# A flow convolution in three reduced-precision products, with a new order of ScalarE's work in a slot

## The chip, the cores and the metric

The kernel runs on one core of one Trainium2 chip. The metric is the device time of one execution, in microseconds. A profiled execution also leaves a trace: for each engine, when each instruction began, how long it took, and what ended the idle time before it. The engines are TensorE (PE, and PEld for its weight loads), VectorE (DVE), ScalarE (ACT), GpSimd (POOL) and SyncE (SP), which issues most transfers.

## What is computed

The input is x, 4 images of 64 channels and 256 x 256 pixels. From the channel mean come four terrain features per pixel; a hidden layer and a second layer make 8 logits of them. Three rounds refine them, then two maps of the result weigh a 3x3 convolution of x:

```python
cur = flow_pref_logits
for _ in range(3):
    w = jax.nn.softmax(cur, axis=1)
    u = jnp.concatenate([w, flow_pref_logits], axis=1)
    d = lrelu(bn_eval(conv(u, fuc_w1, fuc_b1, pad=1), bn2_g, bn2_b))
    cur = cur + conv(d, fuc_w2, fuc_b2)
final_fw = jax.nn.softmax(cur, axis=1)
convergence = jax.nn.sigmoid(calculate_inflow(final_fw))
entropy = -jnp.sum(final_fw * jnp.log(final_fw + 1e-08), axis=1, keepdims=True) / math.log(8.0)
gully, ridge = jnp.split(conv(x, carver_w, carver_b, pad=1), 2, axis=1)
fused = conv(jnp.concatenate([x, convergence * gully, entropy * ridge], axis=1), fusion_w, fusion_b)
return x + fused
```

The "flow convolution" below is the 3x3 `conv(u, fuc_w1, ...)`, split into a part on the logits, made once, and a part on the softmax, made in each round.

## The kernel before

An image is cut into 16 blocks of 16 rows, 64 blocks in all, and a block's main convolution into 8 tiles of two rows (512 pixels). The program is one list of slots, written out by hand; each engine walks the same list, and semaphores tie the engines together. A slot s holds one main tile of one block and, for later blocks, parts of the flow stages; `CONV_AT`, `SOFT_AT`, `MAIN_AT` and so on say at which slot of a block each stage stands. Blocks follow each other by eight slots, so the pattern repeats with s modulo 8. The first main tile is in slot 69; the slots before it run only flow stages, and the last slots only main tiles.

TensorE in a slot: `conv` (the flow convolution, `CP`), `turn` (four transposes of the next slot's softmax or logit rows into `TP`, from tiles that GpSimd's `rows` lays out after halo transfers), `turn_back` (transposes of `KT` into `OP`), one small product or transpose in `HP`, `main` (one product `PX` and 14 products `PP` over x), and in three of eight slots `second_layers` (products into `HP`).

ScalarE in a slot: `KT` (reads `HP`), in six of eight slots three copies `XL`, `XH`, `XS` of a piece of the next x block (lanes 64 to 127), `SZ` (a copy of half of `PX`, for VectorE's sum), `WT` (a copy of `TP`, the moving operand of the next slot's flow convolution), then the readers of `HP` (`FT`, `HD`), `LC` (the logit part of the convolution, in two of eight slots) or the leaky ReLU on `D`, and the exponential `E`.

VectorE in a slot: `T` and `PX` on the main sums, the softmax's sum and reciprocal (`SM`, `MX`), `D` (reads `CP`), `LE` or `CUR` (read `OP`), `XO` (adds `PX` and `SZ` into the output), the softmax's maximum and difference (`MX`, `E`), and pieces of the maps (`IN`, `LN`, `MP`).

The flow convolution is one product in f32: `K1` (L210) against `WT` (L242), both f32. In f32r a tile is held for TensorE's reduced-precision product; x is already kept so, as a high part `XH` and a low part `XL`, and `main` uses them. `CP` and `TP` are one bank each, so `conv` waits until `CP` was read (`cp_read`) and `turn` until `TP` was read (`wt_made`).

Of the kernel before, what the change touches and what calls it, by code (L numbers as in the profile page):

```python
# [7 lines left out]
f32 = mybir.dt.float32  # L8
f32r = mybir.dt.float32r
ACT = mybir.ActivationFunctionType  # L10
ALU = mybir.AluOpType
AXX = mybir.AxisListType.X

P = 128
C = 64
# [4 lines left out]
BANK = 512  # L20
# [166 lines left out]
def program(nc, B, x, vec, tfp1, w2p, mask, fuc1, fuc2, carver, wfgr, wfx, ident, ce, out):  # L187
# [3 lines left out]
    with ctx:  # L191
        def sb(name, shape, dt=f32):
            return ctx.enter_context(nc.sbuf_tensor(name, shape, dt))
# [4 lines left out]
        def sem(name):  # L198
            return ctx.enter_context(nc.semaphore(name))
# [7 lines left out]
        ID = sb("ID", [P, P])  # L207
        T1 = sb("T1", [QPX * PARTS, 4, P], f32r)
        W2P = sb("W2P", [P, 4 * FL])
        K1 = sb("K1", [P, 2, P])  # L210
        K2 = sb("K2", [P, 4 * FL])
        GB = sb("GB", [P, 4])
        EPS = sb("EPS", [P, 1])
# [25 lines left out]
        HW = sb("HW", [P, 2, 2, CR * FL])  # L239
        CUR = sb("CUR", [P, 4, 2, CR * FL])  # L240
        LC = sb("LC", [P, 8, BANK])
        WT = sb("WT", [P, 2, BANK])  # L242
        D = sb("D", [P, 4, BANK])
        E = sb("E", [P, 2, 2, CR * FL])
        MX = sb("MX", [P, 2, 2 * CR])
# [21 lines left out]
        W1 = CBf[0:QPX * PARTS, 768:768 + 3 * C]  # L267
        MK = CBf[0:QPX * PARTS, 1024:1024 + 2 * 4 * P].rearrange("p (h k m) -> p h k m", h=2, k=4)
        MT = CBf[0:QPX * PARTS, 2048:2048 + 4 * P].rearrange("p (k m) -> p k m", k=4)
        LCf = LC[:].rearrange("p g n -> p (g n)")  # L270
        XCS = [XC[:]] + [LCf[:, k * CCH * W:(k + 1) * CCH * W].rearrange("p (c w) -> p c w", w=W) for k in range(2)]

# [24 lines left out]
        rows_done = {x: sem(f"rows{x}") for x in ("lw", 0, 1, 2, 3)}  # L297
        turned = sem("turned")
        wt_made = sem("wt_made")
        conv_made = sem("conv_made")  # L300
        cp_read = sem("cp_read")
        d_made = sem("d_made")
# [228 lines left out]
        def _(pool):  # L531
# [7 lines left out]
            for k in range(2):  # L539
# [2 lines left out]
                c.step(nc.gpsimd.tensor_tensor(GB[:, 2 * k + 1:2 * k + 2], b, GB[:, 2 * k:2 * k + 1], ALU.mult))  # L542
                c.step(nc.gpsimd.tensor_tensor(GB[:, 2 * k + 1:2 * k + 2], GB[:, 2 * k + 1:2 * k + 2], beta, ALU.add))

            w1, w1h, w1l = (W1[:, n * C:n * C + C] for n in range(3))
            for n in (32, 16, 8, 4, 2):
                c.step(nc.gpsimd.tensor_tensor(W1R[:, :, 0:n], W1R[:, :, 0:n], W1R[:, :, n:2 * n], ALU.add))
# [128 lines left out]
        @block.scalar  # L676
        def _(act):
            for dst, src in [(VEC[:], vec), (ID[:], ident), (MK, mask), (CW, carver), (WF, wfgr), (WFX, wfx),
                             (W2P[:], w2p), (K1[:], fuc1), (K2[:], fuc2)]:
                act.dma_start(dst, src).then_inc(weights_loaded, 16)  # L680
            for q in range(QPX * PARTS // 4):
                act.dma_start(W1R[4 * q:4 * q + 4].rearrange("p o r -> p (o r)"), tfp1).then_inc(weights_loaded, 16)
# [68 lines left out]
            for s in S.slots():  # L751
                if s - 1 in S.group:
                    read_group(s - 1)
                piece = S.piece_at(s)
                if piece is not None:
                    b, q = piece
                    if q % 3 == 0:
                        act.wait_ge(x_loaded[q // 3], x_count[b, q // 3])
                    if b > 0:
                        act.wait_ge(sums_made, (b - 1) * TPB + PIECE_FREE[q] + 1)  # L760
                    lines = slice(q * PSL, q * PSL + PSL)
                    above = max(1, q * PSL)
                    nc.scalar.activation(XL[C:P, lines], XF[:, lines], ACT.Copy).then_inc(hi_made, 1)  # L763
                    nc.scalar.activation(XH[C:P, above - 1:q * PSL + PSL - 1], XF[:, above:q * PSL + PSL],  # L764
                                         ACT.Copy).then_inc(hi_made, 1)
                    low = slice(max(2, q * PSL), q * PSL + PSL)
                    nc.scalar.activation(XS[C:P, low.start - 2:low.stop - 2], XF[:, low, 1:1 + W],  # L767
                                         ACT.Copy).then_inc(hi_made, 1)
                m = S.tile_at(s - 1)
                if m is not None:  # L770
                    act.wait_ge(summed, m + 1)
                    if m >= 2:
                        act.wait_ge(done, m - 1)
                    nc.scalar.activation(SU[:, m % 2], PX[m % 2][C:P, :], ACT.Copy).then_inc(upper_read, 1)  # L774
                if s + 1 in S.conv:
                    n = S.conv_no[S.conv[s + 1]]
                    act.wait_ge(turned, n)
                    if n > 2:
                        act.wait_ge(conv_made, n - 2)
                    nc.scalar.activation(WT[:, n % 2], TP[:], ACT.Copy).then_inc(wt_made, 1)  # L780
                if s in S.hp:
                    read_hp(s)
                b = S.block_at(s, MAPS_AT + 1)
                if b is not None:
                    act.wait_ge(inflow_made, b + 1)
                    nc.scalar.activation(IN[:, 3], IN[:, 0], ACT.Exp, scale=-1.0).then_inc(decay_made, 1)
                if s in S.conv:
                    kind, b, g = S.conv[s]
                    n = S.conv_no[kind, b, g]
                    if kind == "lc":  # L790
                        act.wait_ge(conv_made, n)
                        if b >= 4:
                            act.wait_ge(cp_read, S.conv_no[2, b - 4, g])
                        else:
                            act.wait_ge(mean_made, 1)
                        nc.scalar.activation(LC[:, (2 * b + g) % 8], CP[:], ACT.Identity, bias=GB[:, 3:4],  # L796
                                             scale=GB[:, 2:3]).then_inc(cp_read, 1)
                    else:
                        rn = S.round_no[kind, b, g]
                        act.wait_ge(cp_read, n)  # L800
                        nc.scalar.activation(D[:, rn % 4], D[:, rn % 4], ACT.Prelu, alpha=0.2).then_inc(d_made, 1)  # L801
                if s in S.soft:
                    n = S.soft_no[S.soft[s]]
                    act.wait_ge(exp_in, n)
                    nc.scalar.activation(E[:, n % 2], E[:, n % 2], ACT.Exp).then_inc(exp_out, 1)
                b = S.block_at(s, MAPS_AT)
                if b is not None:
                    act.wait_ge(rows_done[3], b + 2)
                    if b > 0:
                        act.wait_ge(mp_made, b)  # L810
                    nc.scalar.activation(by_pixel(LN[:]), own(3, b), ACT.Ln, bias=EPS[:]).then_inc(ln_done, 1)
                b = S.block_at(s, TERRAIN_AT)
                if b is not None:
                    j = b % BPI
                    act.wait_ge(feats_done, 2 * (b // BPI) + (1 if j < UNIT_ROWS[0][1] // CR else 2))
                    if b >= 2:
                        act.wait_ge(hp_made, S.hp_no["features", b - 2])
                    for col in range(2):
                        f = FEAT[:, :, col, j * CR:(j + 1) * CR]
                        dst = FP[:, b % 2].rearrange("p (h c) s -> p h c s", c=2)[:, :, col]  # L820
                        src = shifted(f, [[1, CR], [2 * H, 4]])
                        for dup in range(2):
                            got = nc.scalar.activation(dst[:, :, 8 * dup:8 * dup + 4].bitcast(f32r), src, ACT.Copy)
                        got.then_inc(feat_hi, 1)
                k = S.band_at(s, 9)
                if k is not None:
                    slope(k)

        @block.vector
        def _(dve):  # L830
# [54 lines left out]
            for s in S.slots():  # L885
# [25 lines left out]
                if s in S.conv and S.conv[s][0] != "lc":  # L911
# [4 lines left out]
                    if rn > 4:  # L916
                        dve.wait_ge(hp_made, taken_by[rn - 4])
                    nc.vector.scalar_tensor_tensor(D[:, rn % 4], CP[:], GB[:, 2:3], LC[:, (2 * b + g) % 8], ALU.mult,  # L918
                                                   ALU.add).then_inc(cp_read, 1)

                b = S.block_at(s, LOGITS_AT)
                if b is not None:
                    op_written(s)
# [76 lines left out]
        def _(pe):  # L1000
# [45 lines left out]
            def conv(s):  # L1046
                tile = S.conv.get(s)
                if tile is None:
                    return
                n = S.conv_no[tile]  # L1050
                pe.wait_ge(wt_made, n)
                if n > 1:
                    pe.wait_ge(cp_read, n - 1)
                nc.tensor.matmul(CP[:], K1[:, 1 if tile[0] == "lc" else 0, :], WT[:, n % 2], start=True,  # L1054
                                 stop=True).then_inc(conv_made, 1)

            def second_layers(s):

# [28 lines left out]
            def turn(s):  # L1087
                tile = S.conv.get(s)
                if tile is None:
                    return  # L1090
                kind, b, g = tile
                n = S.conv_no[tile]
                if n > 1:
                    pe.wait_ge(wt_made, n - 1)
                x_ = "lw" if kind == "lc" else kind
                pe.wait_ge(rows_done[x_], b + 1 + g)
                for w in range(4):
                    row = g * (CR // 2) + 2 * w
                    src = tile_of(x_)[:, b % 2, row:row + 4].rearrange("p h c k -> p (h c k)")
                    last = nc.tensor.transpose(TP[:, w * P:w * P + P], src, ID[:])  # L1100
                last.then_inc(turned, 1)
# [106 lines left out]
```

## Time and profile before

| what | value |
|---|---|
| time, median of 3 runs (lowest to highest) | 3202.48 us (3200.68 to 3206.9) |
| the profiled execution: its time, its span | 3195.51 us, 3193.7 us |
| TensorE busy, instructions | 2992.8 us (94%), 13658 |
| VectorE busy | 2266.4 us (71%) |
| ScalarE busy | 2327.0 us (73%) |
| GpSimd busy | 2217.4 us (69%) |
| flow convolution on TensorE (L1054) | 1024 records, 555.3 us |
| granted clock of TensorE, whole span | 0.988 |

The span runs from the first to the last instruction. Busy shares are averages over three parts: loading and the flow stages alone (to 321 us), all stages together (to 3070 us), and main tiles alone. Matmuls are pipelined, so the duration of one record is longer than the distance from its start to the next one's; costs on TensorE are read from starts.

### The profile page before, as it was taken

The numbers are of one execution on the slowest core, as the hardware profiler recorded it, in microseconds if no ns is written. First come the engines' busy times: TensorE is split into PE (matmuls) and PEld (weight loads), VectorE is DVE, ScalarE is ACT, GpSimd is POOL, SyncE is SP. The second block draws the span as 40 slices with busy tenths as digits, with TensorE's granted clock in tenths as the row PEclk, the third lists the DMA queues.
The fourth block names the chain that finished last, engine by engine and source line by source line (L and its number), as shares of the span: only waits on it lengthen the run. The fifth ranks groups of instructions, "written<-read, shape, count | busy, mean of one in ns | idle before, by whom it ended". The sixth has DMA issues, their size and how long they took to land.

```text
span 3193.7 us, 46844 instructions
## 1 busy us (share of the span) xinstructions
PE 2992.8 (94%) x13658; PEld 2061.4 (65%) x13658; DVE 2266.4 (71%) x3933; ACT 2327.0 (73%) x3951; POOL 2217.4 (69%) x3264
## 2 busy tenths in 40 slices
PE   1677999999999999999999999999999999999998
PEld 1334666666666666666666666666666666666676
DVE  5134777777777777777777777777777777777776
ACT  1356777778778777777777787777778777877664
POOL 3646777777777778677777777777776566656664
PEclk9799999999999999999999999999999999999999
DMA  5313555555555555555555555555554544554565
GB/s 152 104 52 90 132 135 131 124 131 137 136 120 135 137 130 127 134 131 137 132 130 124 132 137 140 123 133 131 131 116 101 121 102 110 116 117 106 115 140 108
DMA packets 282444, 394.35 MB, mean 123 GB/s; under 512 B 32416, under 2 KB 257296, under 8 KB 257520
## 3 DMA queue, kind: packets, MB, share of 16 engines
q1 hardware_dynamic: 280800, 388.82, 52.3%
q8 instruction: 113, 1.85, 0.3%
q10 hardware_dynamic: 1392, 2.55, 0.3%
q14 instruction: 139, 1.14, 0.1%
HBM read 278.84 MB, written 69.21 MB: 109 GB/s over the span
## 4 chain that ended last, share of the span: by engine, by line
PE 67%; ACT 11%; POOL 9%; issue 5%; DVE 3%; DMA 2%; SPq 2%; ACTq 0%; POOLq 0%; DVEq 0%
PE PP L1118 25%; PE CP L1054 10%; PE PP L1120 8%; PE TP L1100 5%; PE HP L1068 4%; PE PX L1112 3%; PE PP L1122 3%; PE PP L1121 3%; POOL XL L651 2%; ACT XS L767 2%; ACT XL L763 2%; PE HP L1064 1%; ACT SZ L774 1%; PE OP L1084 1%; ACT XH L764 1%
## 5 line engine op out<-in xcount | busy, mean ns | idle before, releaser
L1118 PE MATMUL PP<-XL,WA 128*128 128x512 f32 x4608 | 1167.1, 398 | 0.0
L1118 PEld LDWEIGHTS PP<-XL,WA 128*128 128x128 f32 x4608 | 874.7, 190 | 197.4 <-issue 1.0
L651 POOL TENSOR_TENSOR XL<-XO,XH 64x774 fp32r<-64x774 f32 x384 | 710.7, 1851 | 30.8
L623 POOL TENSOR_TENSOR E<-E,MX 128x256 f32<-128x256 f32 x256 | 162.3, 634 | 713.6 <-DVE MX L909 712.9
L1054 PE MATMUL CP<-WT,K 128*128 128x512 f32 x1024 | 555.3, 624 | 29.0 <-ACT LC L796 22.7
L896 DVE SCALAR_TENSOR_TENSOR T<-PP,cbias,CB 128x512 f32<-128x512 f32 x512 | 380.7, 744 | 273.7 <-PE PP L1122 273.0
L955 DVE TENSOR_TENSOR XO<-PX,SZ 64x512 f32<-64x512 f32 x512 | 350.2, 684 | 264.2 <-ACT SZ L774 258.3
L774 ACT ACTIVATE SZ<-PX 64x512 f32<-64x512 f32 x512 | 304.7, 595 | 296.6 <-DVE PX L899 289.6
L1120 PE MATMUL PP<-XH,WB 128*128 128x512 f32 x1536 | 444.5, 397 | 0.0
L899 DVE SCALAR_TENSOR_TENSOR PX<-PX,VEC,T 128x512 f32<-128x512 f32 x512 | 388.6, 759 | 18.1
L780 ACT ACTIVATE WT<-TP 128x512 f32<-128x512 f32 x512 | 306.3, 598 | 69.8 <-PE TP L1100 58.2
L1120 PEld LDWEIGHTS PP<-XH,WB 128*128 128x128 f32 x1536 | 290.9, 189 | 70.6
L649 POOL CAST XH<-XO 64x774 fp32r<-64x774 f32 x384 | 316.8, 825 | 27.3 <-PE PP L1122 25.7
L1100 PEld LDWEIGHTS TP<-ID,WW 128*128 128x128 f32 x1536 | 192.1, 142 | 221.3 <-issue 220.6
L763 ACT ACTIVATE XL<-XO 64x774 fp32r<-64x774 f32 x384 | 326.2, 849 | 9.7
L1054 PEld LDWEIGHTS CP<-WT,K 128*128 128x128 f32 x1024 | 171.8, 189 | 245.0 <-issue 211.0
L918 DVE SCALAR_TENSOR_TENSOR D<-CP,GB,LC 128x512 f32<-128x512 f32 x384 | 264.7, 689 | 79.2 <-PE CP L1054 78.1
L654 POOL CAST XS<-XO 64x768 fp32r<-64x768 f32 (+1 forms) x384 | 315.4, 821 | 0.0
L764 ACT ACTIVATE XH<-XO 64x774 fp32r<-64x774 f32 (+1 forms) x384 | 305.7, 796 | 0.0
L739 ACT ACTIVATE KT<-HP,VEC 128x512 f32<-128x512 f32 (+1 forms) x194 | 132.9, 685 | 225.6 <-PE HP L1068 180.9
L767 ACT ACTIVATE XS<-XO 64x768 fp32r<-64x768 f32 (+1 forms) x384 | 290.5, 756 | 0.0
L801 ACT ACTIVATE D<-D 128x512 f32<-128x512 f32 x384 | 241.1, 628 | 10.8 <-DVE D L918 2.4
(150 smaller groups left out, 4476.0 us busy)
## 6 DMA issues: line engine op xcount, KB each, us to landing
CB<-ce_maps SPq DMA_DIRECT2D x256, 512.0 KB, 6.6
XO<-in_x SPq DMA_DIRECT2D x120, 576.0 KB, 5.8
out<-XO SPq DMA_DIRECT2D x128, 512.0 KB, 4.4
XC<-in_x SPq DMA_DIRECT2D x112, 512.0 KB, 3.9
HW<-E SPq DMA_DIRECT2D x512, 56.0 KB, 1.9
HW<-E SPq DMA_DIRECT2D x512, 7.5 KB, 2.0
HL<-LE SPq DMA_DIRECT2D x128, 56.0 KB, 1.9
LC<-in_x SPq DMA_DIRECT2D x5, 1024.0 KB, 15.5
```

The source lines that it names most:

```text
L651: nc.gpsimd.tensor_tensor(XL[0:C, lines], XF[:, lines], XH[0:C, lines].bitcast(f32), ALU.subtract).then_inc(lo_made, 1)
L763: nc.scalar.activation(XL[C:P, lines], XF[:, lines], ACT.Copy).then_inc(hi_made, 1)
L764: nc.scalar.activation(XH[C:P, above - 1:q * PSL + PSL - 1], XF[:, above:q * PSL + PSL], ACT.Copy).then_inc(hi_made, 1)
L767: nc.scalar.activation(XS[C:P, low.start - 2:low.stop - 2], XF[:, low, 1:1 + W], ACT.Copy).then_inc(hi_made, 1)
L774: nc.scalar.activation(SU[:, m % 2], PX[m % 2][C:P, :], ACT.Copy).then_inc(upper_read, 1)
L896: nc.vector.scalar_tensor_tensor(T[:], PP[m % 2][:], cbias[:], maps, ALU.add, ALU.mult).then_inc(scaled, 1)
L899: nc.vector.scalar_tensor_tensor(PX[m % 2][:], PX[m % 2][:], VEC[:, 6:7], T[:], ALU.add, ALU.add).then_inc(summed, 1)
L955: nc.vector.tensor_tensor(dst, PX[m % 2][0:C, :], SU[:, m % 2], ALU.add).then_inc(done, 1)
L1054: nc.tensor.matmul(CP[:], K1[:, 1 if tile[0] == "lc" else 0, :], WT[:, n % 2], start=True, stop=True).then_inc(conv_made, 1)
L1100: last = nc.tensor.transpose(TP[:, w * P:w * P + P], src, ID[:])
L1118: nc.tensor.matmul(acc[:], WA[:, tap], XL[:, o + dr:o + dr + 2, dc:dc + W], start=(tap == 0), stop=False)
L1120: nc.tensor.matmul(acc[:], WB[:, dc], XH[:, o:o + 2, dc:dc + W], start=False, stop=False)
```

## The change

`K1` and `WT` become f32r, that is, high parts. Two new tiles hold what is left, `K1L` and `WL`. The convolution is three products into the same bank: high weights by high rows, low weights by high rows, high weights by low rows. GpSimd makes `K1` and `K1L` once at the start, from weights that now land in a part of `CB` that is free then. `WL` is made by VectorE in each slot with a convolution, after `D` and before `LE`, `CUR` and `XO`; it reads `TP` and `WT`, and so waits for `WT`. TensorE's `turn` also waits for `WL`. On ScalarE, `WT` moves up behind `XL`, then comes `SZ`, and `XH` and `XS` come behind these two. A scratch buffer for transfers is halved in size.

```diff
-        K1 = sb("K1", [P, 2, P])
+        K1 = sb("K1", [P, 2, P], f32r)
+        K1L = sb("K1L", [P, 2, P], f32r)
-        WT = sb("WT", [P, 2, BANK])
+        WT = sb("WT", [P, 2, BANK], f32r)
+        WL = sb("WL", [P, 2, BANK], f32r)
+        K1F = CBf[:, 2560:2560 + 2 * P].rearrange("p (v m) -> p v m", v=2)
...
+            c.step(nc.gpsimd.tensor_copy(K1[:], K1F))
+            c.step(nc.gpsimd.tensor_tensor(K1L[:], K1F, K1[:].bitcast(f32), ALU.subtract))
...
                     nc.scalar.activation(XL[C:P, lines], XF[:, lines], ACT.Copy).then_inc(hi_made, 1)
-                    nc.scalar.activation(XH[C:P, above - 1:q * PSL + PSL - 1], XF[:, above:q * PSL + PSL],
-                                         ACT.Copy).then_inc(hi_made, 1)
-                    low = slice(max(2, q * PSL), q * PSL + PSL)
-                    nc.scalar.activation(XS[C:P, low.start - 2:low.stop - 2], XF[:, low, 1:1 + W],
-                                         ACT.Copy).then_inc(hi_made, 1)
+                if s + 1 in S.conv:
+                    n = S.conv_no[S.conv[s + 1]]
+                    act.wait_ge(turned, n)
+                    if n > 2:
+                        act.wait_ge(conv_made, n - 2)
+                    nc.scalar.activation(WT[:, n % 2], TP[:], ACT.Copy).then_inc(wt_made, 1)
                 m = S.tile_at(s - 1)
                 if m is not None:
                     act.wait_ge(summed, m + 1)
                     if m >= 2:
                         act.wait_ge(done, m - 1)
                     nc.scalar.activation(SU[:, m % 2], PX[m % 2][C:P, :], ACT.Copy).then_inc(upper_read, 1)
-                if s + 1 in S.conv:
-                    n = S.conv_no[S.conv[s + 1]]
-                    act.wait_ge(turned, n)
-                    if n > 2:
-                        act.wait_ge(conv_made, n - 2)
-                    nc.scalar.activation(WT[:, n % 2], TP[:], ACT.Copy).then_inc(wt_made, 1)
+                if piece is not None:
+                    above = max(1, q * PSL)
+                    nc.scalar.activation(XH[C:P, above - 1:q * PSL + PSL - 1], XF[:, above:q * PSL + PSL],
+                                         ACT.Copy).then_inc(hi_made, 1)
+                    low = slice(max(2, q * PSL), q * PSL + PSL)
+                    nc.scalar.activation(XS[C:P, low.start - 2:low.stop - 2], XF[:, low, 1:1 + W],
+                                         ACT.Copy).then_inc(hi_made, 1)
...
+                if s + 1 in S.conv:
+                    n = S.conv_no[S.conv[s + 1]]
+                    dve.wait_ge(wt_made, n)
+                    if n > 2:
+                        dve.wait_ge(conv_made, n - 2)
+                    nc.vector.tensor_tensor(WL[:, n % 2], TP[:], WT[:, n % 2].bitcast(f32), ALU.subtract).then_inc(wl_made, 1)
...
-                nc.tensor.matmul(CP[:], K1[:, 1 if tile[0] == "lc" else 0, :], WT[:, n % 2], start=True,
-                                 stop=True).then_inc(conv_made, 1)
+                nc.tensor.matmul(CP[:], K1[:, part], WT[:, n % 2], start=True, stop=False)
+                nc.tensor.matmul(CP[:], K1L[:, part], WT[:, n % 2], start=False, stop=False)
+                pe.wait_ge(wl_made, n)
+                nc.tensor.matmul(CP[:], K1[:, part], WL[:, n % 2], start=False, stop=True).then_inc(conv_made, 1)
...
                 if n > 1:
                     pe.wait_ge(wt_made, n - 1)
+                    pe.wait_ge(wl_made, n - 1)
...
-    nc = bacc.Bacc("TRN2", target_bir_lowering=False, num_devices=1)
+    nc = bacc.Bacc("TRN2", target_bir_lowering=False, num_devices=1, dynamic_dma_scratch_size=8192)
```

## Rows read from the trace of the kernel before

**Rows 1.** Busy time by stretch: us, then PE, PEld, DVE, ACT, POOL (instructions); PEclk. Second: L1122.

```profile
321.00:3070.00 2749.00, 2702.74 (x12428) 1876.80 (x12427) 2064.05 (x3582) 2129.29 (x3601) 1983.39 (x2916) 1.00 0.55 126
...
321.00:3070.00 2749.00, 189.79 (x481) 90.37 (x481) 1.00 0.55 126
```

**Rows 2.** Waits, 400 to 3000 us: engine, tile, line, releaser: us, times, longest.

```profile
DVE T L896 <- PE PP L1122: 241.1, 268, 3.0
DVE XO L955 <- ACT SZ L774: 221.7, 276, 2.0
ACT SZ L774 <- DVE PX L899: 219.6, 184, 2.7
...
PE OP L1084 <- ACT KT L739: 11.4, 7, 1.8
...
PE CP L1054 <- ACT LC L796: 8.9, 54, 0.5
```

**Rows 3.** Timeline of TensorE, 1845 to 1853 us: start, length, instruction.

```profile
1845.02 1.02 PE L1054 MATMUL CP<-WT,K 128*128 128x512 f32 x2
1845.88 0.60 PE L1100 MATMUL TP<-ID,WW 128*128 128x128 f32 x4
...
1846.79 2.29 PE L1118 MATMUL PP<-XL,WA 128*128 128x512 f32 x9
1848.92 0.87 PE L1120 MATMUL PP<-XH,WB 128*128 128x512 f32 x3
...
1851.16 1.12 PE L1054 MATMUL CP<-WT,K 128*128 128x512 f32 x2
1852.13 0.60 PE L1100 MATMUL TP<-ID,WW 128*128 128x128 f32 x4
...
1856.66 1.02 PE L1054 MATMUL CP<-WT,K 128*128 128x512 f32 x2
```

**Rows 4.** Groups by line, whole span: busy us, mean ns; idle before, releaser.

```profile
L918 DVE SCALAR_TENSOR_TENSOR D<-CP,GB,LC 128x512 f32<-128x512 f32 x384 | 264.7, 689 | 79.2 <-PE CP L1054 78.1
```

**Rows 5.** Timeline of ScalarE in the slot of 1851 us.

```profile
1851.28 0.68 ACT L739 ACTIVATE KT<-HP,VEC 64x512 f32<-64x512 f32 x1 [0.60 <-PE HP L1068]
1851.99 0.85 ACT L763 ACTIVATE XL<-XO 64x774 fp32r<-64x774 f32 x1
1852.74 0.83 ACT L764 ACTIVATE XH<-XO 64x774 fp32r<-64x774 f32 x1
...
1854.34 0.60 ACT L774 ACTIVATE SZ<-PX 64x512 f32<-64x512 f32 x1
1854.96 0.60 ACT L780 ACTIVATE WT<-TP 128x512 f32<-128x512 f32 x1
```

**Rows 6.** Timeline of VectorE in the same slot.

```profile
1853.15 0.42 DVE L945 TENSOR_TENSOR CUR<-OP,LW 128x256 f32<-128x256 f32 x1
1854.96 0.68 DVE L955 TENSOR_TENSOR XO<-PX,SZ 64x512 f32<-64x512 f32 x1 [1.39 <-ACT SZ L774]
```

**Rows 7.** Waits of SyncE's queue, whole span.

```profile
SPq L448 <- ACT XL L763: 18.8, 46, 0.5
```

**Rows 8.** Timelines of ScalarE and TensorE at 1839 us.

```profile
1839.22 0.78 ACT L796 ACTIVATE LC<-CP,GB 128x512 f32<-128x512 f32 x1
...
1840.15 1.10 PE L1054 MATMUL CP<-WT,K 128*128 128x512 f32 x2 [0.16 <-ACT LC L796]
```

**Rows 9.** Timelines of ScalarE and TensorE at 1860 us.

```profile
1860.50 0.77 ACT L708 ACTIVATE HD<-HP,GB 128x512 f32<-128x512 f32 x1
...
1861.77 1.06 PE L1064 MATMUL HP<-HD,W2P 128*32 128x512 f32 x8
```

**Rows 10.** Groups by line: a GpSimd product of 128x256.

```profile
L623 POOL TENSOR_TENSOR E<-E,MX 128x256 f32<-128x256 f32 x256 | 162.3, 634 | 713.6 <-DVE MX L909 712.9
```

**Rows 11.** Timeline of TensorE at 204 us, before the first main tile.

```profile
204.53 1.91 PE L1054 MATMUL CP<-WT,K 128*128 128x512 f32 x2
206.23 1.06 PE L1100 MATMUL TP<-ID,LW 128*128 128x128 f32 x4
```

More of the change, by code:

```diff
@@ L299, in program @@
         wt_made = sem("wt_made")
+        wl_made = sem("wl_made")
         conv_made = sem("conv_made")
@@ L678, in _ @@
             for dst, src in [(VEC[:], vec), (ID[:], ident), (MK, mask), (CW, carver), (WF, wfgr), (WFX, wfx),
-                             (W2P[:], w2p), (K1[:], fuc1), (K2[:], fuc2)]:
+                             (W2P[:], w2p), (K1F, fuc1), (K2[:], fuc2)]:
                 act.dma_start(dst, src).then_inc(weights_loaded, 16)
@@ L761, in _ @@
                     lines = slice(q * PSL, q * PSL + PSL)
-                    above = max(1, q * PSL)
                     nc.scalar.activation(XL[C:P, lines], XF[:, lines], ACT.Copy).then_inc(hi_made, 1)
-                    nc.scalar.activation(XH[C:P, above - 1:q * PSL + PSL - 1], XF[:, above:q * PSL + PSL],
-                                         ACT.Copy).then_inc(hi_made, 1)
-                    low = slice(max(2, q * PSL), q * PSL + PSL)
-                    nc.scalar.activation(XS[C:P, low.start - 2:low.stop - 2], XF[:, low, 1:1 + W],
-                                         ACT.Copy).then_inc(hi_made, 1)
+                if s + 1 in S.conv:
[4 more added lines that the diff above has]
+                    nc.scalar.activation(WT[:, n % 2], TP[:], ACT.Copy).then_inc(wt_made, 1)
                 m = S.tile_at(s - 1)
@@ L1050, in conv @@
                 n = S.conv_no[tile]
+                part = 1 if tile[0] == "lc" else 0
                 pe.wait_ge(wt_made, n)
```

## The prediction

> **What bounds the kernel now.** I read the views from the outside in: busy time of the stretch in which everything runs, then who waits for whom, then one slot instruction by instruction. Between 321 and 3070 us each engine works on all parts of the kernel. There TensorE is busy 2702.74 of 2749 us, 98.3%, at a granted clock of 1.00 (the 2.4 GHz level), while VectorE (2064.05), ScalarE (2129.29) and GpSimd (1983.39) have a quarter of their time free [rows 1]. The stretch holds 481 main tiles, one for each slot, so a slot lasts 2749/481 = 5.72 us, and idle TensorE is 46/481 = 0.10 us of it [rows 1]. The waits say the same: from 400 to 3000 us VectorE waits 241.1 us for main sums of TensorE, and TensorE waits for others only in small sums: 11.4 us for KT, 8.9 us for LC [rows 2]. So a microsecond taken off TensorE is worth nearly a microsecond, until one of these small waits grows. VectorE has 2064.05/481 = 4.29 us of work in a slot of 5.72 and 1.43 free; of that 241.1/455 = 0.53 is the wait for TensorE and 221.7/455 = 0.49 the wait of XO for ScalarE's SZ (455 = 2600/5.72 slots) [rows 1, 2].
>
> **TensorE's part.** Every residue of the slot number modulo 8 has a flow convolution, so each of the 481 slots has one. It is an f32 product now, which shows as two matmul records. From its first start to the start of the next transposes it takes 1845.88 - 1845.02 = 0.86 us where it follows main sums, and 1852.13 - 1851.16 = 0.97 where it follows a second layer (3 slots of 8) [rows 3]. The three new products have the shape and type of the main sums, of which nine take 1848.92 - 1846.79 = 2.13, 0.237 each [rows 3]; three are 0.71. Each of the nine loads weights of its own beside the matmuls, as the three will. So 0.15 is saved in a slot, 481 x 0.15 = 72 us. Where the 0.97 also falls to 0.71, another 180 x 0.11 = 20 us goes; I take none of it, since I can't see what the 0.11 is. Bounds 72 and 92. The first product waits for WT as before; the third waits for WL, and behind that wait stand this slot's transposes, the turn back, the main sums and the second layer.
>
> The rows give three reduced products 0.71 against 0.86, not 3/4 of it. The Trainium skill (FP8 and Floating Point Precision, TensorE Precision Notes) says that a true FP32 product makes four passes, high and low parts of both operands with each other; dropping one of four would leave 0.645, an estimate from that page, and save 481 x 0.215 = 103 us. The measured 0.237 of one reduced product is nearer to this kernel's case, so the sum keeps 0.15.
>
> **VectorE's part.** WL adds one tensor_tensor of 128x512 that reads PSUM, 0.69 us by D's row [rows 4]: 512 of them are 353 us more VectorE, 4.98 us in a slot. D is the nearest row: as many elements, one operand in PSUM and one in SBUF, so I take its 0.69, and see no reason for a large error to either side. What covers it is VectorE's free 1.43. If only the 0.53 before the main sums could take it in, a slot would grow by 0.69 - 0.53 = 0.16. I think most of it goes elsewhere, into the wait for SZ, because of ScalarE's new order. One slot shows it. Now KT starts at 1851.28, XL at 1851.99, two more x copies follow, SZ starts at 1854.34 and WT at 1854.96 [rows 5]; VectorE has done CUR at 1853.57 and then stands still for 1.39 us until SZ is there, so XO starts at 1854.96 [rows 6]. After the change WT takes the place behind XL (1852.74; the transposes, begun at 1852.13 and 0.60 long, are done at 1852.73 [rows 3]) and ends at 1853.34, SZ runs from there to 1853.96, and WL from 1853.36 to 1854.05; CUR (0.42) and XO follow, XO at about 1854.5, 0.46 earlier than now in spite of WL. TensorE wants WL only in the next slot, after 1856.66 + 0.47 (two products) - 0.15, so 2.9 us later. In slots with no such wait VectorE gets later by 0.69, at worst where a softmax and the maps fall together, but it starts most slots idle, and XO is not wanted before the main tile after next.
>
> **ScalarE's part.** Its work is the same. Moved behind WT and SZ are XH and XS, some 1.22 us later in each slot with a piece (SZ to WT is 0.62, twice) [rows 5]. Readers of XH and XS: main sums three or more slots on, and SyncE, which waits for the copies before it loads the next x and now loses 18.8 us there in 46 waits of at most 0.5 [rows 7]; behind that wait are halo and map transfers, but x is read four slots later, so I cost it at nothing. Without that cover it would cost the 1.22 in two slots of a block. Three places are tight:
> LC. It ends ScalarE's slot of KT, three x copies, SZ, WT and HD; there TensorE already waits, and the convolution begins 0.93 after LC began [rows 8]. The chain keeps its length, so one slot of eight gains nothing: 60 blocks x 0.15 = 9 us back.
> HD before the logits: HD begins at 1860.50, the logits' product at 1861.77, 0.5 after HD's end [rows 9]. In that slot (no KT) XL ends some 0.9 us in and the transposes at 0.71 + 0.60 = 1.3, so WT, now behind XL, waits 0.4, with the x copies and HD behind it. The 0.5 is just used up, and I take 0.05 in each of 60 blocks, 3 us (bounds 0 and 24).
> Bands. Around the seven band changes slots are bound by GpSimd or by ScalarE's table loads, as the waits for KT show [rows 2]; I take 6 slots a band that gain nothing, 42 x 0.15 = 6 us (bounds 3 and 20).
>
> **Ends.** GpSimd splits K1 in two more steps at the start, on the chain that sets the first slot: at most 0.63 us each by the 128x256 row [rows 10], +1. Before slot 69 lie 512 - 481 = 31 convolutions. Where TensorE runs at its lower level the pair takes 206.23 - 204.53 = 1.70 [rows 11], and three products would take 3 x 2 x 0.237 = 1.42, -0.28; where LE or CUR of the softmax chain now stands behind WT and WL it comes up to 0.60 + 0.69 = 1.29 later, some 20 times on the way in. Bounds -9 and +26. The convolutions get shorter in the same slots, and a late LE or CUR counts only where it is the last thing waited for, so I take +3. After 3070 us no convolution runs. The smaller scratch buffer has no row of its own: the profile's transfers are all of one kind, issued by SyncE and ScalarE, and I take 0.
>
> **Sum.** -72 + 9 + 3 + 6 + 1 + 3 = -50 us. The profiled execution took 3195.5 us (span 3193.7 and 1.8 around it), which gives 3145.5; the median of the three runs shown stands 7.0 us above it, so I predict 3202.5 - 50 = 3152.5, rounded to 3152.
>
> **Rivals.**
> Larger gain: the 0.97 falls too and the tight places stay loose, 92 us less, 3110; or an f32 product is four equal parts of which one is dropped, so that 0.86 becomes 0.645 and 103 us go, 3100. The second is what the four-pass rule of the Trainium skill named above comes to. For this case speaks that TensorE has little other idle time; against it LC, and the 0.237. Chance 0.07.
> Eaten up on ScalarE: SZ already waits 219.6 us for VectorE in 184 places [rows 2]. SZ now stands before XH, XS, HD, D and LC; when VectorE comes later by 0.69, ScalarE's whole tail does, and HD or D is late for the second layer at a slot's end. If 0.3 us of it reach TensorE in four slots of eight, that is 1.2 us in a block, against the saving of 8 x 0.15: nothing is left, 3190 to 3209. Against it: in the slot walked above VectorE becomes earlier. Chance 0.14, half of it below 3196.
> Slower: VectorE becomes the bound. WL stands in order before XO, CUR and the softmax and waits for WT, which waits for the transposes, which wait for GpSimd's rows, which wait for VectorE's softmax: a ring. If WL does not fill the wait for SZ but comes on top of it, only the 0.53 can take it in, and each slot grows by 0.16: 481 x 0.16 = 77 us, 3280. It decides there: VectorE's work plus waits that can't be used, above 5.72 in a slot. To this case I also count that reduced products don't run at 0.237 with these operands, for which no row speaks. Chance 0.15.
> The forecast, 3110 to 3180: 0.64.
>
> **How the numbers follow.** A change of 0.2% (6.4 us) is about what a measurement of this kernel can tell from none. Faster: 0.64 + 0.07 + half of 0.14 within reach, 0.06, = 0.77; same 0.08; slower 0.15. The range goes from 3105 (all of 92 us, and a little) to 3215, which takes in the case eaten up and leaves out the slower ring and the largest gain, 0.2 together.
>
> **What would show it.** Right: three convolution records 0.24 apart in each slot; XO's wait for SZ (221.7) nearly gone; VectorE's busy time up by 350 us and its wait for main sums smaller, not gone; TensorE's busy time lower and its share still 97 to 98%; the wait for LC up by about 9 us. Wrong: a TensorE wait at the third product for WL, a wait for HD, D or XO of some tenths in every block, or WL taking much more than 0.69.

## The result, and the profile after

| | before | after |
|---|---|---|
| time, median of 5 runs (lowest to highest) | 3202.88 us (3200.68 to 3206.9) | 3185.59 us (3182.4 to 3187.68) |
| ratio, 95% interval | | 0.9943 [0.9933, 0.9954] |
| the profiled execution: its time, its span | 3195.51, 3193.7 | 3186.82, 3184.9 |
| flow convolution on TensorE, its start to the next instruction's start without idle time, mean of the 468 among the main tiles | 0.914 us | 0.772 us |

The kernel is 17 us faster where I predicted 50: the direction is right, and two thirds of the gain are missing. The two profiled executions lie only 8.7 us apart, because that of before stands 7.4 below its median and that of after 1.2 above; what follows compares traces, so it has to explain 8.7.

The page after, parts 1 and 4 (busy time; the chain of work that ended last, followed back from the last instruction, by engine):

```profile
PE 2933.6 (92%) x14170; PEld 2165.2 (68%) x14170; DVE 2544.3 (80%) x4445; ACT 2410.7 (76%) x3951; POOL 2222.1 (70%) x3266
...
PE 50%; POOL 22%; ACT 10%; DVE 7%; issue 7%; DMA 2%; SPq 2%; ACTq 0%; POOLq 0%; DVEq 0%
```

TensorE's share of the chain fell from 67% to 50%, and GpSimd's, of which the prediction hardly speaks, rose from 9% to 22%. The busy time of the main stretch, in the columns of [rows 1]:

```profile
321.00:3070.00 2749.00, 2655.24 (x12968) 1977.98 (x12968) 2328.45 (x4072) 2222.27 (x3624) 2003.70 (x2937) 0.99 0.55 127
```

TensorE is idle for 94 us of it, where it was 46. Which waits these are says the view of the waits, 400 to 3000 us, as in [rows 2]:

```profile
DVE WL L934 <- ACT WT L775: 158.5, 168, 2.5
DVE T L904 <- PE PP L1141: 143.1, 242, 2.4
ACT SZ L781 <- DVE PX L907: 40.2, 67, 3.0
PE CP L1070 <- ACT LC L804: 35.3, 59, 1.5
PE TP L1119 <- POOL LW L597: 21.1, 35, 1.9
PE HP L1082 <- ACT HD L715: 14.6, 6, 2.7
PE OP L1102 <- ACT KT L746: 9.1, 7, 1.4
```

VectorE is what was forecast: its wait for the main sums shrinks from 241.1 to 143.1, XO's wait for SZ (221.7) is gone from the list, and the new wait of WL for WT took its place. TensorE's own waits are not: LC 8.9 has become 35.3, GpSimd's logit rows (LW) 9.7 have become 21.1, HD 2.2 has become 14.6. Two of these stand in the same view of before:

```profile
PE TP L1100 <- POOL LW L590: 9.7, 11, 1.7
...
PE HP L1064 <- ACT HD L708: 2.2, 4, 1.3
```

All of TensorE's waits in this view together went from 41.5 to 87.5 us, 46 more. From the first main tile's start to the last one's it is 2868.9 us before (313.5 to 3182.4) and 2850.2 after (323.4 to 3173.6). Worked out from all starts in that stretch, TensorE is idle for 52.9 us before and 99.3 after, its 468 convolutions take 427.9 and 361.3, and everything else 2388.1 and 2389.6. So 67 us are saved on the convolutions; 46 of them go in waits, 1.5 in the rest, and 10 in a first main tile that starts later. That leaves the 8.8 by which the span is shorter.

By slots, the median distance from the end of one slot's main products to the next one's end, between the starting slots and the last ones (worked out from the timelines; the last column is the experiment e7_three below):

| slot mod 8 | before | after | e7_three |
|---|---|---|---|
| 0 | 6.89 | 6.78 | 6.72 |
| 1 | 5.06 | 4.94 | 4.90 |
| 2 | 5.08 | **5.42** | 4.84 |
| 3 | 6.66 | 6.50 | 6.50 |
| 4 | 5.19 | **5.44** | 4.63 |
| 5 | 5.04 | 4.87 | 4.89 |
| 6 | 6.57 | 6.39 | 6.51 |
| 7 | 5.02 | 4.87 | 4.87 |
| sum | 45.51 | 45.21 | 43.86 |

Six slots of eight gain 0.11 to 0.18 each. Slot 2 loses 0.34 and slot 4 loses 0.25: the first waits for LW, the second for LC. The medians leave out the few long slots at band changes. By means slot 0 goes from 6.92 to 7.27 and slot 6 from 6.92 to 6.56, and the sum from 46.30 to 46.00: the same 0.30, so the band changes move from one slot to another and cost no more in all than before.

**Slot 4, LC.** ScalarE's slot that ends with LC, before (the LC that ends it is in [rows 8], at 1839.22), and then after:

```profile
1834.38 0.69 ACT L739 ACTIVATE KT<-HP,VEC 128x512 f32<-128x512 f32 x1 [2.15 <-PE HP L1068]
1835.10 0.85 ACT L763 ACTIVATE XL<-XO 64x774 fp32r<-64x774 f32 x1
1835.85 0.83 ACT L764 ACTIVATE XH<-XO 64x774 fp32r<-64x774 f32 x1
1836.59 0.83 ACT L767 ACTIVATE XS<-XO 64x768 fp32r<-64x768 f32 x1
1837.45 0.60 ACT L774 ACTIVATE SZ<-PX 64x512 f32<-64x512 f32 x1
1838.07 0.60 ACT L780 ACTIVATE WT<-TP 128x512 f32<-128x512 f32 x1
1838.56 0.77 ACT L708 ACTIVATE HD<-HP,GB 128x512 f32<-128x512 f32 x1
```

```profile
1838.34 0.69 ACT L746 ACTIVATE KT<-HP,VEC 128x512 f32<-128x512 f32 x1 [2.33 <-PE HP L1086]
1839.05 0.85 ACT L769 ACTIVATE XL<-XO 64x774 fp32r<-64x774 f32 x1
1839.92 0.60 ACT L775 ACTIVATE WT<-TP 128x512 fp32r<-128x512 f32 x1
1840.54 0.60 ACT L781 ACTIVATE SZ<-PX 64x512 f32<-64x512 f32 x1
1841.16 0.85 ACT L784 ACTIVATE XH<-XO 64x774 fp32r<-64x774 f32 x1
1841.92 0.83 ACT L787 ACTIVATE XS<-XO 64x768 fp32r<-64x768 f32 x1
1842.78 0.78 ACT L715 ACTIVATE HD<-HP,GB 128x512 f32<-128x512 f32 x1
1843.45 0.77 ACT L804 ACTIVATE LC<-CP,GB 128x512 f32<-128x512 f32 x1
```

The same eight instructions, none of which waits, take 1839.22 - 1834.38 = 4.84 us from KT to LC before and 1843.45 - 1838.34 = 5.11 after. The lengths differ by 0.02 at most; the distances differ by more. XH begins 0.75 after XL, which is 0.85 long: it starts 0.10 before XL ends. WT begins 0.87 after XL. In these two slots a start ahead of the other's end stands where both instructions take the same lanes to the same lanes (XL, XH and XS all take lanes 0 to 63 to 64 to 127; WT, HD, LC and KT all lanes straight; SZ takes 64 to 127 to 0 to 63). The old order has three changes of kind between KT and LC, the new one five: KT-XL, XL-WT, WT-SZ, SZ-XH, XS-HD. Two overlaps are lost by it, XL with XH and WT with HD. On TensorE this and the faster products make the convolution wait 0.59 us for LC, where it waited 0.16 [rows 8]; three products follow, 0.30, 0.24 and 0.23 apart:

```profile
1844.37 0.47 PE L1070 MATMUL CP<-WT,K 128*128 128x512 f32 x1 [0.59 <-ACT LC L804]
1844.67 0.40 PE L1071 MATMUL CP<-WT,K1L 128*128 128x512 f32 x1
1844.91 0.39 PE L1073 MATMUL CP<-WL,K 128*128 128x512 f32 x1
1845.14 0.60 PE L1119 MATMUL TP<-ID,WW 128*128 128x128 f32 x4
```

**Slot 2, LW.** GpSimd from the softmax's normalisation to the end of the logit rows, with what TensorE does next, before and then after:

```profile
1813.65 0.64 POOL L623 TENSOR_TENSOR E<-E,MX 128x256 f32<-128x256 f32 x1 [3.33 <-DVE MX L909]
...
1828.62 0.21 POOL L590 COPY LW<-LW 128x32 f32<-128x32 f32 x1
...
1828.98 0.52 PE L1100 MATMUL TP<-ID,LW 128*128 128x128 f32 x3
```

```profile
1817.64 0.63 POOL L630 TENSOR_TENSOR E<-E,MX 128x256 f32<-128x256 f32 x1 [3.22 <-DVE MX L917]
...
1821.70 1.27 POOL L604 TENSOR_TENSOR XC<-XC 128x512 f32<-128x512 f32 x1
...
1827.30 0.73 POOL L613 TENSOR_TENSOR PART<-XC 128x256 f32<-128x256 f32 x1
...
1832.60 0.21 POOL L597 COPY LW<-LW 128x32 f32<-128x32 f32 x1
...
1832.95 0.41 PE L1119 MATMUL TP<-ID,LW 128*128 128x128 f32 x2 [0.39 <-POOL LW L597]
```

Through this stretch GpSimd goes from one instruction to the next without a pause: 1832.81 - 1817.64 = 15.17 us of work. Before it was 15.18 (1813.65 to 1828.83), with TensorE just behind it. The softmax comes out of TensorE's slots, so the chain starts as early as before in a slot, but TensorE now gets through slots 7, 0 and 1 faster and stands at its end. L604 and L613 are sums over channels for a later band; they stand in the chain in some slots only.

**HD at band changes.** The six HD waits, 14.6 us together, come once at a band change (2.15 to 2.71 us each) and not in each block. One of them in the timelines of VectorE, ScalarE and TensorE after:

```profile
2045.89 1.55 DVE L880 RECIPROCAL SX<-TX 128x224 f32<-128x224 f32 x1
...
2048.88 0.76 DVE L907 SCALAR_TENSOR_TENSOR PX<-PX,VEC,T 128x512 f32<-128x512 f32 x1
...
2049.67 0.59 ACT L781 ACTIVATE SZ<-PX 64x512 f32<-64x512 f32 x1 [1.99 <-DVE PX L907]
...
2051.89 0.78 ACT L715 ACTIVATE HD<-HP,GB 128x512 f32<-128x512 f32 x1
...
2052.72 1.10 PE L1082 MATMUL HP<-HD,W2P 128*32 128x512 f32 x8 [2.15 <-ACT HD L715]
```

VectorE makes the terrain features of the new band first, so its PX is late; SZ waits 1.99 us for it, and all that stands behind SZ waits with it. SZ waited there before too (1.20 us in this block, at 2047.80), but HD then began 1.12 us after SZ, with only WT between them; after the change XH and XS stand between, and it begins 2.22 after.

### The profile page after: what moved, and what is told of

Its sections match the earlier page's. It is cut to its first block, busy times and chain, and to the rows that moved or that the text cites. A ratio compares the mean times of both kernels' runs of the same rounds, so it can differ in the third digit from the quotient of the medians.

```text
span 3184.9 us, 48892 instructions
## 1 busy us (share of the span) xinstructions
PE 2933.6 (92%) x14170; PEld 2165.2 (68%) x14170; DVE 2544.3 (80%) x4445; ACT 2410.7 (76%) x3951; POOL 2222.1 (70%) x3266
## 4 chain that ended last, share of the span: by engine, by line
PE 50%; POOL 22%; ACT 10%; DVE 7%; issue 7%; DMA 2%; SPq 2%; ACTq 0%; POOLq 0%; DVEq 0%
PE PP L1137 19%; POOL XL L658 7%; PE PP L1139 6%; PE TP L1119 4%; PE HP L1086 4%; POOL XH L656 3%; POOL XS L661 3%; PE CP L1070 3%; PE PX L1131 3%; PE PP L1141 2%; PE PP L1140 2%; PE CP L1071 2%; PE CP L1073 2%; POOL XC L604 2%; DVE PX L907 2%
## 5 line engine op out<-in xcount | busy, mean ns | idle before, releaser
L934 DVE TENSOR_TENSOR WL<-TP,WT 128x512 fp32r<-128x512 f32 x512 | 350.6, 685 | 225.6 <-ACT WT L775 225.3
L775 ACT ACTIVATE WT<-TP 128x512 fp32r<-128x512 f32 x512 | 306.0, 598 | 227.8 <-PE TP L1119 223.3
L656 POOL CAST XH<-XO 64x774 fp32r<-64x774 f32 x384 | 316.8, 825 | 28.0 <-PE PP L1141 26.4
L784 ACT ACTIVATE XH<-XO 64x774 fp32r<-64x774 f32 (+1 forms) x384 | 312.7, 814 | 9.3
L661 POOL CAST XS<-XO 64x768 fp32r<-64x768 f32 (+1 forms) x384 | 308.2, 803 | 0.0
L1070 PE MATMUL CP<-WT,K 128*128 128x512 f32 x512 | 232.0, 453 | 54.7 <-ACT LC L804 51.5
L1070 PEld LDWEIGHTS CP<-WT,K 128*128 128x128 f32 x512 | 97.2, 190 | 262.9 <-issue 243.9
```

Source lines behind the costliest of these rows:

```text
L656: nc.gpsimd.tensor_copy(XH[0:C, lines], XF[:, lines]).then_inc(lo_made, 1)
L661: nc.gpsimd.tensor_copy(XS[0:C, low.start - 2:low.stop - 2], XF[:, low, 0:W]).then_inc(lo_made, 1)
L934: nc.vector.tensor_tensor(WL[:, n % 2], TP[:], WT[:, n % 2].bitcast(f32), ALU.subtract).then_inc(wl_made, 1)
L1070: nc.tensor.matmul(CP[:], K1[:, part], WT[:, n % 2], start=True, stop=False)
```

## The experiments

My theory after reading: the products save what was forecast, and three fixed places (LC, the logit rows, HD at bands) and the start give most of it back. Rivals: VectorE's WL eats the gain; or ScalarE's new order alone costs it; or the saving itself is smaller where other work surrounds it.

**One part alone: the order, e1_order.** The kernel before, with the change's edit of ScalarE only (shortened here; it is the part of the diff above on ScalarE):

```diff
                     nc.scalar.activation(XL[C:P, lines], ...)
+                WT[:, n % 2] <- TP        (with its waits)
                 SU[:, m % 2] <- PX        (SZ, with its waits)
+                XH, XS <- XF
-                WT[:, n % 2] <- TP
```

> The kernel before with ScalarE's new order alone: one f32 product, no WL. Theory (the order itself makes ScalarE's chain in the slot with KT, three x copies, SZ, WT, HD and LC longer, by the 0.27 us that the changed kernel shows between KT and LC): TensorE's wait for LC at the convolution rises from 0.16 to about 0.43 us in some 57 blocks, 8.9 to 24 us, and HD comes late for the logits in the band blocks (about 10 us): 3215 to 3230 us. Rival (the wait for LC grew only since TensorE got faster and VectorE later): wait for LC stays at 9 us and the time at 3203 us, within 5.

3210.86 us, ratio 1.0015 [1.0005, 1.0024]. TensorE's waits in the view of 400 to 3000 us begin with these two:

```profile
PE CP L1055 <- ACT LC L797: 25.2, 57, 1.1
PE HP L1065 <- ACT HD L708: 11.1, 6, 2.1
```

The convolution is the old one here, and LC (8.9 before) and HD (2.2) already wait as expected. So 16 of LC's 26 us more come from the order; the other 10, by difference, come with the products. The time itself rose less than these waits: it lies below the 3215 to 3230 expected, and above the rival's 3208. By itself the order is worth slightly less than nothing.

**The other part alone: the products, e2_products.** The changed kernel with ScalarE's old order (the diff above the other way round).

> The changed kernel with ScalarE's old order (XL, XH, XS, SZ, WT): three products and WL. Theory: the wait for LC is 0.16 + 0.15 = 0.31 us a block (18 us), but WL has to wait for WT until about 5.5 us into a slot with KT, so XO and the softmax come 1 to 2 us later and TensorE waits for VectorE's XO or WL: 3190 to 3230 us. Rival (VectorE has room enough, the order is only a loss): 3165 to 3180 us, faster than the changed kernel.

3560.42 us, ratio 1.1105 [1.109, 1.112]: neither. Its chain by engine, and two of its waits (400 to 3400 us):

```profile
DVE 34%; ACT 28%; issue 22%; PE 8%; POOL 5%; DMA 2%; SPq 1%; ACTq 1%; DVEq 0%; POOLq 0%
```

```profile
DVE WL L933 <- ACT WT L787: 627.1, 337, 5.3
...
ACT SZ L781 <- DVE PX L906: 365.2, 241, 4.1
```

TensorE holds 8% of the chain, VectorE and ScalarE hold it by turns: WL waits for WT, WT stands behind SZ, SZ waits for VectorE's PX, and VectorE's PX stands behind the last slot's WL. This is the ring of the slower rival, at more than four times its price. The new order, with WT ahead of SZ and of two x copies, opens it (no run moves WT past SZ alone). So the order that costs 0.15% alone is the condition for the products to be of use.

**LC moved up, e3_lc_up.** The changed kernel, LC directly behind WT (the lines of LC shortened):

```diff
                     nc.scalar.activation(WT[:, n % 2], TP[:], ACT.Copy)
+                if s in S.conv and S.conv[s][0] == "lc":
+                    nc.scalar.activation(LC[:, (2 * b + g) % 8], CP[:], ...)   (with its waits)
                 m = S.tile_at(s - 1)
...
-                    if kind == "lc":
-                        nc.scalar.activation(LC[:, (2 * b + g) % 8], CP[:], ...)
```

> The changed kernel with LC right behind WT instead of at the end of ScalarE's slot. Theory (the end of LC alone sets the start of the next convolution in one slot of eight): wait for LC from 35 to under 3 us, time 3186 - 30 = 3155 us, within 8. Rival (that slot is as much bound by GpSimd or VectorE, the wait comes back under another name): 3175 to 3190 us.

3153.53 us, ratio 0.9834 [0.9819, 0.9848]: 32 us below the changed kernel, as expected. The wait for LC is out of the view; KT (9.1) shows 14.0 and the softmax rows (6.7) 13.9.

**WL left out, e4_no_wl.** The changed kernel without VectorE's new operation and the waits on it; the third product is made again from the low weights:

```diff
-                pe.wait_ge(wl_made, n)
-                nc.tensor.matmul(CP[:], K1[:, part], WL[:, n % 2], start=False, stop=True)
+                nc.tensor.matmul(CP[:], K1L[:, part], WT[:, n % 2], start=False, stop=True)
...
-                    nc.vector.tensor_tensor(WL[:, n % 2], TP[:], WT[:, n % 2].bitcast(f32), ALU.subtract)
```

> The changed kernel without WL: VectorE doesn't make it, and the third product takes K1L and WT once more, so TensorE has the same three products and the low part of the rows is left out of the convolution. Theory (WL is mostly covered; what is lost is lost on ScalarE's order and GpSimd's chain): wait for LC stays at 33 to 36 us, wait for LW's rows at 20 to 25 us, HD's wait falls from 15 to about 8, the time before the first main tile by 5 to 10: 3165 to 3180 us. Rival (WL on VectorE is what eats the gain): 3135 to 3155 us.

3171.67 us, ratio 0.9895 [0.9881, 0.991]. WL costs 14 us, where 33 of the predicted gain are missing. The two traces are 17.5 us apart in their spans: 7.7 of it lie before the main tiles (the first of these now starts at 315.7, against 323.4 with WL) and 9.9 among them. The waits of the main stretch stay (LC 35.3, LW 22.2), except that HD falls from 14.6 to 10.5. So VectorE's WL has a share in what is given back, but the larger places do not come from it.

**GpSimd's channel sums two slots later, e5_chunks.** The changed kernel:

```diff
-            at = 64 * k - 92
+            at = 64 * k - 90
```

> The changed kernel with GpSimd's sums for the channel mean of the next band begun two slots later (two slots of eight before the logits' rows instead of in them). Theory (from the softmax's reciprocal of one slot to the logits' rows three slots later GpSimd works without a pause, 15.2 us in both kernels, and TensorE, faster now, waits at its end): wait for LW's rows from 22 to under 8 us, 3165 to 3175 us. Rival (the rows are late since VectorE makes LE behind WL, so their halo transfers land late): the wait stays above 15 us, 3180 to 3190.

3159.59 us, ratio 0.9862 [0.9849, 0.9876]: 26 us below the changed kernel. The wait for LW falls from 21.1 to 6.6, that for LC stays (35.6). More came back than the 14.5 that this wait lost. From the first main tile to the last one TensorE is idle for 81.5 us instead of 99.3, and its own instructions take 9.3 less, 6 of them on the convolutions; why these got shorter is not shown.

**HD ahead of SZ in the logits' slot, e6_hd_up.** The changed kernel:

```diff
+                hd_first = s % 8 == 7 and s in S.hp and S.hp[s][0] == "hidden"
+                if hd_first:
+                    read_hp(s)
                 m = S.tile_at(s - 1)
...
-                if s in S.hp:
+                if s in S.hp and not hd_first:
                     read_hp(s)
```

> The changed kernel with HD ahead of SZ in the one slot of eight that ends with the logits. Theory (in band blocks VectorE makes the next band's features first, SZ waits for it, and HD behind SZ is late for the logits): wait of the logits for HD from 15 to under 3 us, 3170 to 3178 us. Rival (the band blocks are bound by something next to it, the wait moves to LC or the rows): 3182 to 3190 us.

3183.28 us, ratio 0.9935 [0.9923, 0.9948]: about 2 us below the changed kernel, whose interval [0.9933, 0.9954] overlaps this one. The wait for HD is gone, and these have grown by 5.8, 2.8 and 5.9:

```profile
PE CP L1073 <- ACT LC L807: 41.1, 65, 1.5
PE TP L1122 <- POOL LW L597: 23.9, 41, 1.9
PE OP L1105 <- ACT KT L746: 15.0, 13, 1.4
```

That is 14.5, as much as HD was. This is what the rival said: the wait moves on to the next late thing. In the trace the stretch among the main tiles is 6.8 us shorter, but the first main tile starts at 327.8 instead of 323.4; why it does is open.

**All three moves, e7_three.** The changed kernel with the edits of e3_lc_up, e5_chunks and e6_hd_up.

> The changed kernel with LC right behind WT, the channel sums two slots later and HD ahead of SZ in the slot of the logits, all three. Theory (the three waits are apart, their prices add to what LC alone gave): 3154 - 16 - 11 = 3127 us, within 10. Rival (they share slots, TensorE waits for the next one): 3140 to 3155 us.

3113.91 us, ratio 0.9721 [0.9708, 0.9735], 72 below the changed kernel and the fastest version that computes everything. It lies below the 3117 to 3137 expected: the sum of the three single moves is 32 + 26 + 2 = 60, and together they give more. What is left of TensorE's waits:

```profile
PE TP L1123 <- POOL WW L597: 17.2, 15, 2.5
PE OP L1106 <- ACT KT L746: 16.8, 11, 2.1
PE TP L1123 <- POOL LW L597: 5.6, 5, 1.2
```

**What breaks ScalarE's overlap, e8_lanes.** The changed kernel; XS takes constants (`still`, a view of the weights `WA`) that lie on lanes 64 to 127, so that its lanes are straight, with size and order unchanged (its output is therefore not x; the lines are shortened):

```diff
-                    nc.scalar.activation(XS[C:P, ...], XF[:, low, 1:1 + W], ACT.Copy)
+                    nc.scalar.activation(XS[C:P, ...], still.rearrange("p (r w) -> p r w", w=W), ACT.Copy)
```

> The changed kernel with XS copied from constant weights on the lanes that it writes (64 to 127) instead of from x on lanes 0 to 63; part of the main convolution's input is therefore not x. Same size and type. Theory (ScalarE starts an instruction some 0.1 us before the one before it is done only where both have the same lane mapping from input to output): XH to XS, now 0.76 us from start to start, becomes 0.86. Rival (it hangs on waits, or on PSUM against SBUF as the input): XH to XS stays 0.76. XS to HD or D, now 0.86, shows whether a straight mapping on 64 lanes counts as the same as one on 128.

One execution, 3197.37 us. ScalarE's timeline:

```profile
1854.35 0.85 ACT L784 ACTIVATE XH<-XO 64x774 fp32r<-64x774 f32 x1
1855.22 0.84 ACT L788 ACTIVATE XS<-WA 64x768 fp32r<-64x768 f32 x1
1856.09 0.63 ACT L810 ACTIVATE D<-D 128x512 f32<-128x512 f32 x1
```

XS begins 0.87 after XH, where it was 0.76 (1841.16 to 1841.92): the overlap of 0.1 is lost with nothing changed but where the data lie. D begins 0.87 after XS, so straight lanes 64 to 127 followed by straight lanes 0 to 127 do not overlap either. TensorE's wait for LC grows from 35.3 to 44.0.

**The products' worth without the late places, e9_f32_three.** The kernel before with ScalarE's new order and the three moves; the convolution stays one f32 product, and there is no WL.

> The kernel before (one f32 product, no WL) with ScalarE's new order and the three moves of the kernel at 3113.9 us (LC behind WT, channel sums two slots later, HD ahead of SZ before the logits). It differs from that kernel in the products and WL alone. Theory (three products save 0.15 us of TensorE in each slot, 72 us, less 8 for WL before the first main tile, and the waits alone ate it in the changed kernel): 3114 + 64 = 3178 us, within 10. Rival (the moves give the gain by themselves, the products little): 3115 to 3145 us.

3158.54 us, ratio 0.9858 [0.9842, 0.9875]. It lies between the two expectations and in neither: the order and the moves are worth 46 us to the f32 kernel, and the products, with WL, another 44.6 on top.

**WL's price in the moved kernel, e10_no_wl_three.** e7_three without WL, as in e4_no_wl.

> The kernel at 3113.9 us (three moves) without WL: VectorE doesn't make it, the third product takes K1L and WT once more, so the low part of the rows is left out. Theory (WL is covered among the main tiles, it costs only the 8 us before the first one): 3102 to 3110 us. Rival (with the other waits gone, VectorE's 0.69 a slot is next): 3070 to 3095 us.

3104.44 us, ratio 0.969 [0.9675, 0.9704]: WL costs 9.5 us there, so the three products alone bring 3158.54 - 3104.44 = 54 us.

## Why the prediction was wrong

The time lies within the range, between the forecast of 3110 to 3180 and the rival "eaten up on ScalarE" with 3190 to 3209; the gain is a third of what the sum gave. The steps that failed are the length of ScalarE's chain to LC (9 us forecast, 26 measured) and GpSimd, for which the sum has no term (11 measured). Between the two traces 41 of the 50 us are missing: 17.4 at LC, 11.4 at LW, 5.9 at the start, 5.4 on the convolutions, 3.4 at HD and the bands together and 1.5 on the rest of TensorE's work, less some 4 by which its other waits became shorter.

**TensorE's saving: right.** The rows gave 0.15 a slot, the two traces have 0.914 - 0.772 = 0.14 in the mean. Without a wait before it the median convolution went from 0.857 to 0.699 behind main sums and from 0.962 to 0.802 behind a second layer, 0.16 each. Five convolutions after took 1.25 to 1.45 us: each follows an HD wait at a band change, in which TensorE had stood still for 2.15 to 2.71 us, and the granted clock during it was 0.50 (the 1.2 GHz level) in four and 0.60 in one. Of the 512 convolutions 468 lie among the main tiles and 44 before them, not 481 and 31 as the prediction counted. The three products are 0.23 to 0.24 apart, as the main sums were [rows 3]. The 0.11 that I could not explain after a second layer stayed, so its 20 us were rightly not counted: in such a slot the convolution took 0.79 (1854.99 to 1855.78), in a slot without it 0.69 (1860.31 to 1861.00). By the four-pass rule of the Trainium skill (FP8 and Floating Point Precision, TensorE Precision Notes) three of four would have taken 0.645, an estimate from that page. No slot read here has it; the measurement decides for 0.69 to 0.79. As a forecast of the gain the rival "larger gain" falls with it, although e7_three shows 3114 us once the late places are out of the way, by moves that are no part of the change.

**VectorE: right, but for the busy time.** WL takes 685 ns and XO's wait for SZ fell to almost nothing, by the groups of the whole span:

```profile
L934 DVE TENSOR_TENSOR WL<-TP,WT 128x512 fp32r<-128x512 f32 x512 | 350.6, 685 | 225.6 <-ACT WT L775 225.3
...
L970 DVE TENSOR_TENSOR XO<-PX,SZ 64x512 f32<-64x512 f32 x512 | 350.6, 685 | 37.3 <-ACT SZ L781 22.3
```

In the slot that answers to [rows 5, 6] XO starts 3.27 us behind KT (1858.38 - 1855.11) against 3.68 before (1854.96 - 1851.28): 0.41 earlier, where the walk through the slot gave 0.46. VectorE's busy time rose by 278 us and not by the 350 forecast; the lengths of its instructions add up to 321 more, and they overlap each other more. In the view of 400 to 3000 us no product waits for WL, and one weight load does, for 0.4.

**ScalarE, LC: wrong, and the largest miss.** "The chain keeps its length, so one slot of eight gains nothing" was put at 9 us back. The chain grew by 0.27 us, and the wait rose by 26.4. The rows to see it stood in the trace before: XH begins 0.75 after XL although XL takes 0.85 [rows 5]. I took the length of a chain as fixed whatever its order, on an engine where some neighbours overlap, and the change breaks two of the four overlaps between KT and LC. e1_order (the order alone), e8_lanes (lanes alone) and e3_lc_up (LC out of the chain, 32 us back) show it from three sides.

**GpSimd: wrong, a term that is missing.** The sum has none for GpSimd after the start. I looked at its share (1983.39 of 2749 us [rows 1]) and not at a stretch of it. From the softmax's normalisation to the logit rows it works 15.2 us without a gap, and TensorE's wait of 9.7 us at its end stood in the same view as [rows 2]. It costs 11.4 us more wait now, and 26 us came back in e5_chunks.

**HD and bands: wrong place, size in the bounds.** "HD before the logits" took 0.05 us in each of 60 blocks, from WT's wait for the transposes. In ordinary blocks nothing shows; the 12.4 us lie in the six blocks at band changes, and it is SZ that waits there, with XH and XS now between it and HD. That is the mechanism of the rival "eaten up on ScalarE" (SZ waits for VectorE, the tail behind it), there alone. e6_hd_up shows that curing it by itself gives almost nothing, and by the means of the slots the band changes together cost what they cost before. That HD and bands came out near the 9 us of the sum is in part luck, since the place was another.

**The start: +4 forecast, +10 measured**, in the bounds of -9 and +26. e4_no_wl gives 7.7 of it to WL. Up to the first main tile the granted clock was 0.91 before, 0.87 after and 0.91 in e4_no_wl; how much of the delay is the wait and how much the clock is not shown.

**The slower rival** was real in its ring and misjudged in its size: 77 us forecast, 357 in e2_products. It needs the old order, which the change does not have.

**The rest.** In the moved kernels the products and WL are worth 44.6 us, not 72 or 67 (41.2 between the two spans). From e9_f32_three to e7_three the 468 convolutions save 72.4 (420.6 to 348.2), so the forecast of the saving was met there. The start takes 10 of it (314.9 to 325.0), and TensorE's idle time 14 (36.9 to 50.7), most of it for softmax rows and KT (17.2 + 16.8 against 9.3 + 13.3). TensorE's other instructions take the last 7; why is open.

## What to carry to other kernels

When one engine is taken down by 0.1 us a slot, the gain is decided by whoever stands just behind it: list every wait of the bounding engine, also the ones of 10 us, follow each of them back along its engine to the last pause, and read how much slack that chain has. Take an engine's chain from starts, not from durations, before and after a reorder. And try the parts of a change apart: the reorder alone cost 0.15% here, and without it the products cost 11%.

## What the runs showed of the hardware

ScalarE started an instruction about 0.1 us before the one ahead of it ended where both took the same lanes to the same lanes: in the slot of before, 0.75 from XL (0.85 long) to XH, 0.49 from WT (0.60 long) to HD and 0.66 from HD (0.77 long) to LC. Where the mapping changed, it started 0.02 after that end: 0.87 from XL (0.85) to WT after, and 0.87 from XH (0.85) to XS in e8_lanes. Two more changes of mapping in a slot made the same eight instructions 0.27 us longer. The lanes of two neighbours are not the whole rule: the pair FT (96 straight lanes) and IN (128 straight lanes) overlapped by 0.10 in the changed kernel (802.99, 0.60 long, to 803.49), and did not in e8_lanes (811.04 to 811.66), where only the XS ahead of them differs. Why is open. The Trainium skill (ScalarE: Activation LUTs, What ACT_TABLE_LOAD costs) says that activations one behind the other overlap by about 93 ns. The runs here agree with 0.09 to 0.11 between instructions of one mapping, and show none of it between those of two.
